# Writing out the last turn of two attention loops, and fetching the re-laid rows into another buffer

### What is the reference?

```python
x = x + L0_xattn(layernorm(x), ctx)     # 32 batches, 16-wide heads, 257 keys each
x = x + L0_attn(layernorm(x))           # gated linear attention
x = x + L0_ffn(layernorm(x))            # butterfly layers
x = x + L1_xattn(layernorm(x), ctx)     # 12 heads of 64, normalized queries and keys
x = x + L1_attn(layernorm(x))           # linear attention along the batch axis, gated MLP
x = x + L1_ffn(layernorm(x))            # mixture of experts

def L1_xattn(x, tab_x):                 # per batch
    kv_in = layernorm(tab_x)
    q = layernorm(layernorm(x) @ Wq); k = layernorm(kv_in @ Wk); v = kv_in @ Wv
    return softmax(q @ k.T * scale) @ v @ Wo + bo

def L1_attn(x):                         # h = transpose(layernorm(x), (1, 0, 2)):
    ...                                 # it mixes along the 32 batches, for each of the 32 rows
```

### Which lines change?

1. Both loops now run `NT // 2 - 1` turns, and the last turn is written out behind them as straight code. In it every step for a batch past the end of the turn is left out, on all engines, and so are the loads for them and, in the second stage, the query steps of tiles that don't exist. The count of a step that is left out is added to the next step that is done.
2. The rows of `turned` are read into `cross_space`, whose first part (the weights Wq and part of Wk of the second cross-attention) is no longer in use by then, instead of into `x_sb`. The rows of the first 28 batches are read during the last tile; those of the last 4 when its store has landed. Both reads are issued by SyncE at the end of the cross-attention's block. The next stages use `cross_space` as their `x`; the old `x_sb` holds the gate there, and `cross_space` also holds a buffer (`early`).

```diff
@@ Steps
-        self.counted = 0
+        self.counted = self.left = 0
+    def left_out(self, steps):
+        self.left += steps
+
+    def one(self):
+        steps, self.left = 1 + self.left, 0
+        return steps
@@ every step of both stages, like this one
-                    mm.then_inc(pe.sem, 1)
+                    mm.then_inc(pe.sem, pe.one())
@@ first cross-attention, SyncE
-                with sp.Fori(0, NT // 2) as i:
+                def turn(i, final):
                     for u in range(2):
                         sp.wait_ge(pe.sem, of_tile(pe, "lk", u - 2, i))
                         load_last(u, i)
                         for j in range(TB):
                             n = u * TB + j
-                            sp.wait_ge(pe.sem, of(pe, "v", n, i))
-                            load_context(n + TB, i)
-                        sp.wait_ge(pe.sem, of(pe, "s", u * TB + 3, i))
-                        load_queries(u + 2, i)
-                sp.wait_ge(qt_in[1], 16 * (NT // 2 + 1))
+                            if not final or n + TB < N:
+                                sp.wait_ge(pe.sem, of(pe, "v", n, i))
+                                load_context(n + TB, i)
+                        if not final:
+                            sp.wait_ge(pe.sem, of(pe, "s", u * TB + 3, i))
+                            load_queries(u + 2, i)
+
+                with sp.Fori(0, NT // 2 - 1) as i:
+                    turn(i, False)
+                turn(NT // 2 - 1, True)
@@ first cross-attention, TensorE (ScalarE and VectorE likewise)
-                with te.Fori(0, NT // 2) as i:
+                def turn(i, final):
+                    def ahead(step, n):
+                        if final and n >= N:
+                            pe.left_out(1)
+                        else:
+                            step(n, i)
+
                     for n in range(N):
                         u, last = n // TB, n % TB == TB - 1
                         transposes(n, i)
                         if n % TB == 0:
                             te.wait_ge(dve.sem, of_tile(dve, "res", u - 1, i))
-                        values(n + 3, i)
+                        ahead(values, n + 3)
                         weighted(n, i)
                         if last:
                             last_probs_T(u, i)
-                        keys(n + 4, i)
+                        ahead(keys, n + 4)
                         if last:
                             last_keys(u, i)
-                        scores(n + 3, i)
+                        ahead(scores, n + 3)
                         if last:
-                            output(n, u, i)
+                            if not final or n + 4 < N:
+                                te.wait_ge(act.sem, of(act, "kT", n + 4, i))
+                            output(u, i)
+
+                with te.Fori(0, NT // 2 - 1) as i:
+                    turn(i, False)
+                turn(NT // 2 - 1, True)
@@ second cross-attention, TensorE
+                    def other_tiles(n):
+                        return final and queries_step(n)[0] >= 2
...
-                        key_square(n + 2, i)
+                        ahead(key_square, n + 2)
                         if last:
                             last_probs_T()
                         mixed_context(n, i)
...
-                        key_scale(n + 2, i)
+                        ahead(key_scale, n + 2)
                         tile, step = queries_step(n)
-                        heads_queries(tile, step, i)
-                        scores(n + 2, i)
+                        if other_tiles(n):
+                            pe.left_out(1)
+                        else:
+                            heads_queries(tile, step, i)
+                        ahead(scores, n + 2)
                         if last:
                             values(u, i)
-                        context_T(n + 3, i)
+                        ahead(context_T, n + 3)
...
@@ second cross-attention, SyncE
+                def load_turned(batches):
+                    for j in range(TB):
+                        rows = slice(j * S + batches.start, j * S + batches.stop)
+                        sp.dma_start(c.x_late[rows, :, :], by_column(c.dram["turned"], j)[batches]).then_inc(c.turned, 16)
...
+                        if final and u == 1:
+                            sp.wait_ge(c.stored_tiles, 16 * (NT - 1))
+                            load_turned(slice(0, NB - TB))
                         sp.wait_ge(dve.sem, of_tile(dve, "res", u, i))
                         sp.dma_start(c.dram["turned"][bass.ds((2 * i + u) * TB, TB)].rearrange("b s d -> (b s) d"),
                                      c.X[:, bass.ds(2 * i + u, 1), :].rearrange("p t d -> p (t d)")).then_inc(c.stored_tiles, 16)
+
+                with sp.Fori(0, NT // 2 - 1) as i:
+                    turn(i, False)
+                turn(NT // 2 - 1, True)
+                sp.wait_ge(c.stored_tiles, 16 * NT)
+                load_turned(slice(NB - TB, NB))
@@ the stage after it
+        gate = [c.X[:, h * HT:(h + 1) * HT, :] for h in H]
+        c.X = c.x_late
...
-        early = both("early", [P, 8 * D])
+        early = [c.cross_space[:, (NT + 8 * h) * D:(NT + 8 * h + 8) * D] for h in H]
...
             def _(sp):
-                sp.wait_ge(c.stored_tiles, 16 * NT)
-                for j in range(TB):
-                    sp.dma_start(c.X[j * S:(j + 1) * S, 0:NT, :], by_column(c.dram["turned"], j)).then_inc(turned, 16)
                 for name, (dst, src) in c.moe_loads.items():
                     sp.dma_start(dst, src).then_inc(c.loaded[name], 16)
@@ VectorE, before its first norm there
-                ve.wait_ge(turned, 16 * TB)
+                ve.wait_ge(c.turned, 16 * 2 * TB)
@@ build
+        c.x_late, c.turned = c.cross_space[:, 0:NT * D].rearrange("p (t d) -> p t d", t=NT), c.sem("turned_in")
         stage_l1_cross(c)
-        c.cross.close()
...
+        c.cross.close()
```

More of the change, by code:

```diff
@@ L731, in keys_out @@
                                              bias=c.col("L0_xattn_bk", m))
-                    nc.scalar.copy(kT[n % 2][:, :, D:D + 1], klast[:, :, bass.ds(i * N + n, 1)]).then_inc(act.sem, 1)
+                    nc.scalar.copy(kT[n % 2][:, :, D:D + 1], klast[:, :, bass.ds(i * N + n, 1)]).then_inc(act.sem, act.one())
                 def exps(n, i):
@@ L758, in _, with turn, ahead @@
                 act.skip_to_end(sc)
-                with sc.Fori(0, NT // 2) as i:
+                def turn(i, final):
+                    def ahead(step, n):
+                        if final and n >= N:
+                            act.left_out(1)
+                        else:
+                            step(n, i)
                     for n in range(N):
                         sc.wait_ge(pe.sem, of(pe, "pT", n, i))
[L762 to L765, removed]
+                        nc.scalar.copy(probsT[:, 1, :], B[6][:, :]).then_inc(act.sem, act.one())
+                        ahead(exps, n + 2)
+                        ahead(last_probs, n + 1)
+                        ahead(keys_out, n + 4)
+                with sc.Fori(0, NT // 2 - 1) as i:
+                    turn(i, False)
+                turn(NT // 2 - 1, True)
             @block.vector
@@ L864, in _, with turn, ahead @@
                 ve.wait_ge(pro["rstd"], 3)
-                with ve.Fori(0, NT // 2) as i:
+                def turn(i, final):
+                    def ahead(step, n, steps=1):
+                        if final and n >= N:
+                            dve.left_out(steps)
+                        else:
+                            step(n, i)
                     for n in range(N):
@@ L878, in _ @@
                             xt = c.X[:, bass.ds(2 * i + u, 1), :].rearrange("p t d -> p (t d)")
-                            nc.vector.tensor_tensor(xt, xt, B[0][:, 0:D], ALU.add).then_inc(dve.sem, 1)
+                            nc.vector.tensor_tensor(xt, xt, B[0][:, 0:D], ALU.add).then_inc(dve.sem, dve.one())
+                with ve.Fori(0, NT // 2 - 1) as i:
+                    turn(i, False)
+                turn(NT // 2 - 1, True)
 def stage_l0_gla(c):
@@ L1643, in _, with turn, ahead @@
                 nc.gpsimd.tensor_tensor(c.X[:, :, :], c.X[:, :, :], bc(c.rep("L1_xattn_bo"), 1, NT), ALU.add).then_inc(ready, 1)
-                with gp.Fori(0, NT // 2) as i:
+                def turn(i, final):
+                    def ahead(step, n, steps, of_turn=N):
+                        if final and n >= of_turn:
+                            pool.left_out(steps)
+                        else:
+                            step(n, i)
                     for n in range(N):
                         if n % TB == 2:
[L1647 to L1650, removed]
+                            ahead(last_keys, n // TB + 1, 1, 2)
+                        ahead(key_root, n + 2, 2)
+                        ahead(context_root, n + 3, 2)
+                        ahead(last_probs, n + 1, 1)
```

(37 more changed lines are left out.)

156 lines of the change are left out of this document (83 added, 73 removed).

### What did one profiled run look like?

The page is one execution under the profiler, slowest core; times in us unless marked ns, Lnnn a source line. Parts: engine busy times, 40 slices in busy tenths (PEclk is TensorE's granted clock), DMA queues, the critical chain, the costliest instruction groups (busy, mean ns, idle before and its releaser), DMA issues. The chain is left out here.

```text
span 1330.7 us, 23040 instructions
## 1 busy us (share of the span) xinstructions
PE 1106.0 (83%) x8226; PEld 795.4 (60%) x8226; DVE 621.1 (47%) x1618; ACT 412.0 (31%) x1072; POOL 218.4 (16%) x323
## 2 busy tenths in 40 slices
PE   6989999998566975766899999999992957998997
PEld 3557767774444653335677777777772854555664
DVE  3356666665543123543655554564555643233232
ACT  0145544554221210113433443443441323012121
POOL 5992000001212100012211211111110000000000
PEclk9899999999685997886999999999996966998999
DMA  7011111125000000001110011011005000000001
GB/s 207 17 54 42 48 48 47 49 77 168 0 0 0 0 1 3 0 28 51 45 49 20 29 48 48 0 48 49 18 30 162 1 4 2 0 0 1 0 0 32
DMA packets 51797, 47.62 MB, mean 36 GB/s; under 512 B 13896, under 2 KB 44272, under 8 KB 51472
## 3 DMA queue, kind: packets, MB, share of 16 engines
q1 hardware_dynamic: 47522, 46.67, 11.8%
q10 hardware_dynamic: 4208, 0.12, 0.2%
HBM read 37.90 MB, written 2.33 MB: 30 GB/s over the span
## 5 line engine op out<-in xcount | busy, mean ns | idle before, releaser
L1693 PE MATMUL banks<-l_kvT,l_QT 128*128 128x257 f32 x408 | 98.4, 390 | 0.0
L1717 PE MATMUL banks<-l_probsT,l_xh 128*128 128x384 f32 x256 | 88.1, 487 | 5.2 <-DVE l_probsT L1973 5.2
L1693 PEld LDWEIGHTS banks<-l_kvT,l_QT 128*128 128x128 f32 x408 | 75.1, 191 | 13.8 <-issue 0.2
L1911 DVE CUSTOM_DVE_ANT_0 l_sco<-banks,l_rkB 128x257 f32<-128x257 f32 x102 | 38.3, 423 | 91.7 <-PE banks L1693 91.7
L596 PE MATMUL banks<-l_ctxT,L_xattn_Wk_sb 128*128 128x256 f32 x288 | 72.3, 394 | 7.6 <-DVE l_v L821 5.7
L604 PE MATMUL banks<-L_xattn_Wv_sb,l_ctxT 128*128 128x256 f32 x280 | 67.7, 385 | 1.9 <-ACTq L47 1.9
L1717 PEld LDWEIGHTS banks<-l_probsT,l_xh 128*128 128x128 f32 x256 | 46.2, 190 | 31.4 <-issue 5.7
L596 PEld LDWEIGHTS banks<-l_ctxT,L_xattn_Wk_sb 128*128 128x128 f32 x288 | 52.1, 191 | 20.6 <-DVE l_v L821 10.1
L737 ACT ACTIVATE l_probs<-banks,l_nmax 128x257 f32<-128x257 f32 x136 | 63.0, 483 | 2.4 <-DVE l_nmax L817 2.4
L2591 PE MATMUL banks<-mo_xnT,moe_W_sb 128*128 128x512 f32 x128 | 59.3, 610 | 2.3 <-DVE mo_xnT L2661 2.3
L2673 DVE SCALAR_TENSOR_TENSOR x_sb<-banks,mo_G,x_sb 128x512 f32 x32 | 22.5, 746 | 80.5 <-PE banks L2613 80.5
(11 more groups left out here) (445 smaller groups left out, 2191.1 us busy)
## 6 DMA issues: line engine op xcount, KB each, us to landing
l_ctxT<-in_ctxT SPq DMA_DIRECT2D x36, 257.0 KB, 2.7
l_ck<-in_ctx SPq DMA_DIRECT2D x36, 256.0 KB, 3.5
moe_W_sb<-in_moe_W SPq DMA_DIRECT2D x2, 2048.0 KB, 14.4
l_qTt<-l_qT SPq DMA_DIRECT2D x10, 384.0 KB, 3.7
l_qt<-l_space SPq DMA_DIRECT2D x10, 256.0 KB, 2.4
L_attn_w_sb<-in_L_attn_w SPq DMA_DIRECT2D x3, 768.0 KB, 6.8
x_sb<-in_x SPq DMA_DIRECT2D x1, 1024.0 KB, 6.8
W<-in_cols SPq DMA_DIRECT2D x1, 1024.0 KB, 11.3
```

The costliest lines, as they stand in the source:

```text
L1693: mm = nc.tensor.matmul(B[3 + g][:, 0:KEYS], QT[u % 2][:, k, j, 4 * g:4 * g + 4, :].rearrange("p h q -> p (h q)"), kvT[:, j, k, :], start= ...
L1717: mm = nc.tensor.matmul(B[6 + m][:, 0:384], xh[:, n % TB, h, m * XW:m * XW + P], probsT[:, h, :], start=(h == 0), stop=(h == 1))
```

### How fast was the old version?

| | us |
|---|---|
| median of 3 runs | 1337.09 |
| lowest, highest | 1332.28, 1338.99 |
| the profiled execution | 1332.66 |
| its span in the profile | 1330.7 |

### What did the forecast say?

The prediction took TensorE to bound both loops; gains of 10 us (first loop), 12.5 (second loop) and 0.5 (hand-over) sum to 23, of which 22 were kept, giving 1315 us, range 1308 to 1325.

### Faster or slower?

Change in run time: -1.5%.

| | before | after |
|---|---|---|
| median of 4 runs, us | 1336.45 | 1313.89 |
| lowest, highest | 1332.28, 1338.99 | 1313.16, 1321.61 |
| span of the profiled execution | 1330.7 | 1311.7 |

The ratio is 0.9846, with a 95% interval of 0.9815 to 0.9876: 20.6 us less (16.6 to 24.7). It is not the ratio of the two medians, which lie 22.6 us apart, within that interval.

What follows compares the result with a forecast made beforehand.

Steps and rivals of the forecast that it cites:

- TensorE bounds both loops: Both loops: TensorE is busy 75 and 77 of 80 us near their ends, so removed matmuls shorten the path until another chain takes over.
- hidden waits: Second loop: copies of probabilities (twice 0.7 us), last softmax 0.8, scaled output 0.9, copy before output product 0.4 appear.
- The first loop gives 10 us: First loop's last turn: some 15 us of key, value and scores steps go, 5 us come back, a gain of about 10.
- the term for what is given back: First loop's end: last batches hang on the softmax, about 5 us each beside 2.5 us of TensorE work; 5 us taken back.
- The hand-over gives 0.5 us: Between the blocks: VectorE's 3.70 us wait for re-laid rows shrinks to about 0.5, as last reads precede the barrier.
- the issue of the four last reads: Hand-over: SyncE waits 1.7 us for the store, then issues four transfers for 1.6 to 2.7 us, delaying VectorE's weight preparation.
- One us is kept back for code that is run once: Whole kernel: of the 23 us summed, 22 are kept, for the entry into code that is run once.
- The rival that straight code stalls at each batch: Straight code is fetched late on every engine: 1.6 us at each of 16 batches, 26 us return, about 1340 us; no separate chance.

### Why was the prediction right, and where it was not?

The prediction was 1315 us; the kernel took 1313.9, and 1.5% less than before. The main cause of the gain is the work that is no longer done in the last turn of the second cross-attention. With that loop put back whole (and the rows read as before) 13.5 us return in its last turn, 79.3 to 92.8 us, and the kernel stands at 0.9950 of the time before (0.9927 to 0.9972) instead of 0.9846 (0.9815 to 0.9876). With both last turns written out but nothing left out it stands at 0.9975 (0.9953 to 0.9997): it is the removed steps that pay, not the straight code. The prediction's steps one by one:

1. *TensorE bounds both loops, so its removed work comes off the path until another chain takes over.* Right. In the second loop 16 us of matmuls were to go and 3 to 4 us of hidden waits to appear, net 12 to 13. Against the same straight code with the steps in it, TensorE was busy for 15.7 us less in the last turn (71.8 instead of 87.6) and idle for 3.5 us more, and the turn took 12.2 us less. The waits in it are there to be read: 1.68 and 0.61 us for the copies of the probabilities, 0.86 before the last transposes, 1.00 before the values, 0.95 before the output product.

2. *The first loop gives 10 us.* Wrong in size: its last turn with the way into the next stage went from 37.9 to 34.1 us, 3.8 us. The step that failed is the term for what is given back, 5 us of softmax chain: of the 15 us taken out, some 11 came back. The softmax chain was there, but the term left out what the clock costs. TensorE stood idle for 1.59 and 1.84 us between the last batches and was busy for 2.70 of the 5 us from 290 us on; its granted clock then fell to 0.50, which is 1.2 GHz, and stayed there into the next stage. Eight transposes took 1.97 instead of 1.09 us, the output product 2.07 instead of 1.13, and the 16 products that open the next stage 3.65 instead of 1.94. With 13 matmuls whose result nobody reads put into the gaps, the same stretch took 30.0 us, 4.1 less for more work. In that execution another drop of the clock (0.66 from 285 to 290 us) fell into its first batch, ahead of the added matmuls; behind it the stretch was 5.5 us shorter than in the changed kernel (24.1 against 29.6). So the loss to the clock is about 5.5 us of the 6.2 that were missing; the rest stays open. That the gaps bring the clock down is borne out by eight executions: in the three with open gaps it fell in the tail (34.1, 34.2 and, where it fell later, 31.2 us), in the two with filled gaps it stayed at 1.00 behind the first added matmul, and so it did to the end of the loop in the three whose last turn kept all its steps. What is not explained are the drops of about 3 us that come in single full tiles of the loop too. The Trainium skill, "TensorE: Matmul & The Clock Gate", section "What's actually happening", has it that the throttled state is the default and activity releases it; the trace agrees, with 1.00 down to 0.50 where the gaps opened. Its section "A second HAM failure mode: psum-queue depth-cycling" tells of a bfloat16 kernel in which frequent short idle times between groups of matmuls made the clock go to and fro between its two levels. Here, too, no long pause came before the fall: no single gap was above 1.84 us.

3. *The hand-over gives 0.5 us, since the last reads stand in front of the barrier.* The mechanism was right, the sum was not: it cost 0.6 us. VectorE waited 5.7 us at the barrier where it had waited 1.4, and its first norm started 10.3 us after the last residual instead of 9.6. The removed wait of 3.70 us was to win over the later barrier; the barrier came 4.3 us later. The term that was too small is the issue of the four last reads, put at 1.6 to 2.7 us: it took 2.79, behind 1.8 us for the store. With the last reads moved behind the barrier the wait there fell to 1.2 us, and 3.2 us of waiting for the data came in its place, so the norm still started 9.0 us after the residual. Reading seven eighths of the rows early thus bought 0.6 us there: four reads took 2.73 us to issue for 256 KB each and 2.80 for 32 KB each, and the data was there 7.7 and 7.2 us after the first issue.

4. *One us is kept back for code that is run once.* With the last turns written out but nothing left out, it costs 0.6 us in the first loop (27.86 + 27.80 us for the last two tiles, against 27.59 + 27.51 where they are a turn of the hardware loop) and gains 1.3 us in the second, where the stall of 1.6 us behind the loop's branch falls away. The rival that straight code stalls at each batch, for 26 us in all, is out.

So one of the four terms held. In the stretches that the change touches the gain was 16.7 us, against 22 predicted; the prediction's base less 16.7 us would be 1320, within the stated range. That the measured 1313.9 lies so close to 1315 is luck: the other 2.3 us between the two profiled executions lie in stretches that the change doesn't touch. The ratio's interval, 16.6 to 24.7 us, has room for both 16.7 and 22, so the whole times alone can't show that the terms were off.

### What carries over to other kernels?

A software pipeline that runs its look-ahead past the end can have it cut off, and what that is worth is the bounding engine's removed time less the waits that it had hidden; here that sum held where the clock held (12.2 us in the second loop, against 12 to 13 expected). Check that second condition: where removed matmuls leave TensorE with gaps, price what follows at the lower clock too, into the next stage. And a transfer issued in front of a barrier moves the barrier; count the whole chain (store, issue, reads) from the last result, as a smaller read shortened it little here (9.0 us against 9.6).

### What did the runs show of the hardware that I had not expected?

- More work made the tail shorter: with 13 matmuls whose result nobody reads, 30.0 us instead of 34.1, and a kernel at 0.9817 (0.9787 to 0.9847) of the time before, where the changed one had 0.9846 (0.9815 to 0.9876). The stretch shows the difference, the whole times don't.
- When the clock falls varies between executions of the same code: in the first loop's tail it fell before the transposes of the last batch in one (34.1 us) and only at the last output product in another (31.2 us); in the second loop's tail, with gaps of 0.61 to 1.68 us and TensorE busy for 3.32 of the 5 us from 965 us on, it stayed up in four executions of five and fell in one, where the 48 products of the values took 4.51 us instead of 2.84.
- Four reads took about the same time to issue at 32 KB as at 256 KB each, 2.80 and 2.73 us.
- Behind the back edge of the second loop TensorE waited 1.6 to 1.9 us for VectorE's copy, at that of the first not measurably, and in straight code of the same steps not at all.
